# First expert layer read by one gather per tile instead of scattered rows, weight units reordered, in a four-layer kernel on one core

**Trace summary.** How to read it: one execution, slowest core, us unless ns; L and a number is a source line. 1 busy time by engine, 2 the same in 40 slices (tenths; PEclk the granted TensorE clock), 3 DMA queues, 4 the chain that set the end, 5 groups by cost and what they waited for, 6 DMA issues and landing times.

```text
span 553.3 us, 7943 instructions
## 1 busy us (share of the span) xinstructions
PE 440.8 (80%) x1902; PEld 285.9 (52%) x1903; DVE 457.0 (83%) x788; ACT 233.3 (42%) x445; POOL 202.3 (37%) x228
## 2 busy tenths in 40 slices
PE   0778400699999999984386999996899999999984
PEld 0555300355665555652273767763456655656553
DVE  4999889399999999986766799778799979998963
ACT  5111511244454444433452445555358856623221
POOL 4532047577444444424717455567200010000000
PEclk9988755699999999997557899997999999999989
DMA  7995012222111111104797233320000000000000
GB/s 259 432 432 245 0 48 95 58 77 76 38 38 41 45 47 38 38 28 143 253 326 290 77 95 107 117 77 10 1 0 0 1 1 1 9 12 17 9 9 20
DMA packets 23012, 49.94 MB, mean 90 GB/s; under 512 B 3313, under 2 KB 16369, under 8 KB 22225
## 3 DMA queue, kind: packets, MB, share of 16 engines
q1 hardware_dynamic: 18048, 37.79, 18.5%
q0 software_dynamic: 3792, 10.88, 6.6%
q10 hardware_dynamic: 1152, 1.05, 0.6%
HBM read 37.39 MB, written 12.32 MB: 90 GB/s over the span
## 4 chain that ended last, share of the span: by engine, by line
PE 46%; DVE 27%; issue 12%; POOL 8%; DMA 2%; ACT 2%; DVEq 1%; SPq 0%; POOLq 0%; ACTq 0%
PE psA L610 14%; PE psB L610 12%; PE psY L610 12%; PE psH L558 5%; POOL slots L449 3%; DVE acc L1217 3%; DVE later L1203 2%; DVE spare L1243 2%; DVE both_b L1445 2%; DVE big L1418 2%; POOL ek L470 2%; PE psX L558 2%; POOL v_cb L470 2%; POOL slots L485 1%; DVE later L1234 1%
## 5 line engine op out<-in xcount | busy, mean ns | idle before, releaser
L610 PE MATMUL psA<-big,xgT 128*128 (+3 forms) x220 | 86.4, 505 | 1.7 <-ACT xgT L919 1.6
L610 PE MATMUL psB<-big,xgT 128*128 (+3 forms) x220 | 82.1, 484 | 0.0
L610 PE MATMUL psY<-big,hT_b 128*128 (+3 forms) x280 | 67.2, 380 | 2.0 <-ACT hT_b L934 1.2
L610 PEld LDWEIGHTS psB<-big,xgT 128*128 128x128 f32 (+1 forms) x220 | 36.9, 168 | 36.2 <-issue 26.2
L610 PEld LDWEIGHTS psY<-big,hT_b 128*128 128x128 f32 (+1 forms) x280 | 50.4, 191 | 8.3 <-issue 1.5
L919 ACT ACTIVATE xgT<-psX 128x256 f32<-128x256 f32 (+1 forms) x55 | 20.8, 378 | 75.5 <-PE psX L558 75.5
L610 PEld LDWEIGHTS psA<-big,xgT 128*128 128x128 f32 (+1 forms) x220 | 34.5, 172 | 25.3 <-issue 16.2
L427 POOL TENSOR_TENSOR acc<-acc,ratio 128x256 f32<-128x256 f32 x21 | 20.8, 989 | 62.9 <-DVE acc L1211 62.9
L1217 DVE RECIPROCAL acc<-acc 128x256 f32<-128x256 f32 x24 | 41.8, 1740 | 0.5 <-POOL acc L427 0.5
L541 POOL TENSOR_TENSOR v_cb<-ek,ratio (+1 forms) x16 | 12.6, 801 | 80.3 <-ACT ek L1157 77.4
L1211 DVE TENSOR_TENSOR_SCAN acc<-decay,later,spare 128x256 f32<-128x256 f32 x48 | 33.4, 738 | 4.4 <-ACT spare L903 1.9
(11 more groups left out here) (262 smaller groups left out, 1032.8 us busy)
## 6 DMA issues: line engine op xcount, KB each, us to landing
big<-w_in SPq DMA_DIRECT2D x3, 4096.0 KB, 32.2
big<-w_in SPq DMA_DIRECT2D x6, 704.0 KB, 9.9
xg<-slots SPq DMA_DIRECT2D x31, 128.0 KB, 2.0
slots<-r SPq DMA_DIRECT2D x3, 1024.0 KB, 10.1
spare<-w3q_in POOLq DMA_DIRECT2D x12, 256.0 KB, 3.0
ys<-y_b SPq DMA_DIRECT2D x23, 128.0 KB, 1.7
big<-w_in SPq DMA_DIRECT2D x3, 768.0 KB, 11.5
big<-w_in SPq DMA_DIRECT2D x6, 352.0 KB, 4.1
```

What stands on the lines that cost most here:

```text
L610: mm = pe.matmul(ps, a, b, start=(i == 0), stop=(i == len(terms) - 1))
```

**Old kernel.**

| what | value |
|---|---|
| time, median of 3 runs | 557.2 us (556.69 to 557.42) |
| profiled execution: its own time, its span | 555.21 us, 553.3 us |
| mean granted TensorE clock | 0.901 of full speed |
| busy: PE, DVE, ACT, POOL | 80%, 83%, 42%, 37% |
| chain that ended last | PE 46%, DVE 27%, issue 12%, POOL 8% |

**Computes.**

```python
# x, side: (4, 256, 256), so 1024 tokens of 256 channels
base = sigmoid(x) * (nf + nb - ekv + euk*v) / max(df + db - ek + euk, 1e-8)   # scans forward and backward
x = x + L0_ffn(base)   # 8 experts of width 512, two experts per token, 23 tiles of 128 slots at most
x = x + L1_ffn(base)   # 8 experts of width 352, one per token with a capacity of 128, plus a shared expert
x = x + L2_ffn(base)   # width 704, fp8-rounded weights and activations, scales per row
x = x + L3_ffn(base)   # width 1024, fp8-rounded in blocks of 32
```

**Patch.**

- Layer 0: the rows are written once, in token order, to `c_rows0` behind one zero row. The map from token to slot is inverted: DVE makes two one-hot tables (offset in the tile, tile), TensorE multiplies them in 16 small matmuls, and the sum is the token of each slot. GpSimd then gathers each tile's 128 rows by one indirect DMA, in the loop. No slots are zeroed or scattered.
- The three early groups go: all 24 groups run in the tile loop, the first of them with tile 0, and DVE makes `ekv`, which GpSimd made before.
- Layer 2 units: DVE keeps the largest value, the scales and the two rounding steps; ScalarE divides, takes the absolute value and scales the result. The last of the five units is rounded after the first tile of results is added.
- Layer 3 units: each goes one tile earlier, unit 0 ahead of the layer 1 routing; its product and the load of the next units stand ahead of and between the layer 1 scatters. The three last units of layer 2 move forward as well, the last one into the layer 1 tiles.

```diff
-        slots0 = nc.dram_tensor("slots0", [T0 * P, CH], FP32, kind="Internal").ap()
+        c_rows0 = nc.dram_tensor("c_rows0", [1 + TOK, CH], FP32, kind="Internal").ap()
...
+        slot_ab = sb("slot_ab", [P, 2 * TILES], I32)
+        slot_a, slot_b = slot_ab[:, 0:TILES], slot_ab[:, TILES:2 * TILES]
+        tile_ab, offset_ab = (sb(n, [P, 2 * TILES], I32) for n in ("tile_ab", "offset_ab"))
+        token_of = sb("token_of", [P, T0], I32)
+        token_f = sb("token_f", [P, T0])
...
-            for i in range(0, T0, TILES):
-                n = min(TILES, T0 - i)
-                sp.dma_start(slots0[i * P:(i + n) * P, :].rearrange("(p r) c -> p (r c)", p=P), zeros[:, 0:n * CH])\
-                  .then_inc(zeros_put, 16)
+            sp.dma_start(c_rows0[0:1, :], zeros[0:1, 0:CH]).then_inc(c_rows_put, 16)
             sp.dma_start(slots1[0:TOK, :].rearrange("(p r) c -> p (r c)", p=P), zeros).then_inc(zeros_put, 16)
             for src, dst in ((w1_0_in, w1_0), (w3_0_in, w3_0), (w2_0_in, w2_0)):
                 sp.dma_start(dst, src).then_inc(ld_w0, 16)
...
-            sp.wait_ge(scattered0, 16 * 2 * TILES)
-            load_slots(S0, slots0, 0, None)
-            load_slots(S0, slots0, 1, 1)
+            for t in range(TILES):
+                sp.wait_ge(c_made, t + 1)
+                sp.dma_start(c_rows0[1 + t * P:1 + (t + 1) * P, :], c0[:, t, :]).then_inc(c_rows_put, 16)
             with sp.Fori(0, T0 - 2) as t:
-                load_slots(S0, slots0, t + 2, t + 2)
                 store_results(S0, ys0, t, t + 1)
...
-            pool.wait_ge(zeros_put, 16 * ((T0 + TILES - 1) // TILES + 1))
-            pool.wait_ge(routed, 1)
-            for t in range(TILES):
-                for slot in (slot_a, slot_b):
-                    pool.indirect_dma_start(
-                        out=slots0, out_offset=bass.IndirectOffsetOnAxis(ap=slot[:, t:t + 1].bitcast(U32), axis=0),
-                        in_=c0[:, t, :], in_offset=None).then_inc(scattered0, 16)
+            def gather_x0(t):
+
+                pool.indirect_dma_start(
+                    out=xg[:, :], out_offset=None, in_=c_rows0,
+                    in_offset=bass.IndirectOffsetOnAxis(ap=token_of[:, t:t + 1].bitcast(U32), axis=0))\
+                    .then_inc(S0.x_in, 16)
+
+            pool.wait_ge(c_rows_put, 16 * (1 + TILES))
+            pool.wait_ge(tokens_known, 1)
+            gather_x0(0)
+            pool.memset(ekv_z[:, :, TIME:TIME + 1], 0.0).then_inc(ekv_made, 1)
+            pool.wait_ge(S0.xT_ps, 1)
+            gather_x0(1)
+            pool.wait_ge(zeros_put, 16)
+            pool.wait_ge(idx2_set, 1)
             pool.wait_ge(euk_exp, EUK0 + KT)
-            pool.wait_ge(scattered0, 16 * 2 * TILES)
-            pool.memset(ekv_z[:, :, TIME:TIME + 1], 0.0).then_inc(ekv_made, 1)
-            pool.tensor_tensor(ekv_z[:, :, 0:TIME], ek, v_cb[:, :, :], ALU.mult).then_inc(ekv_made, 1)
-            pool.wait_ge(idx2_set, 1)
-            assert GROUPS - EARLY == U2
-            for g in range(EARLY, GROUPS):
-                add_own_terms(GROUPS + g, g, meanwhile=(2 * (g - EARLY), 2 * (g - EARLY) + 1))
+            for g in range(GROUPS):
+                pool.wait_ge(S0.xT_ps, g + 2)
+                gather_x0(g + 2)
+                add_own_terms(GROUPS + g, g, meanwhile=(2 * g, 2 * g + 1) if g < U2 else ())
             pool.wait_ge(euk_exp, EUK0 + (LAYERS - 1) * KT)
-            for layer in (2, 3):
-                with pool.Fori(0, GROUPS) as g:
-                    add_own_terms(layer * GROUPS + g, g)
+            for j in range(2 * GROUPS, LAYERS * GROUPS):
+                t = j - GROUPS + 2
+                if t < T0:
+                    pool.wait_ge(S0.xT_ps, t)
+                    gather_x0(t)
+                add_own_terms(j, j % GROUPS)
...
+            unit3_result(0, 0)
+            load_unit3(2, 0)
+            pool.wait_ge(routed, 2)
+            for t in range(TILES // 2):
+                scatter1(t)
+            unit3_result(1, 1)
+            load_unit3(3, 1)
+            for t in range(TILES // 2, TILES):
+                scatter1(t)
+
...
+                steps.enter(pair - 2, 1)
                 for i in range(2):
                     unit3_result(2 * pair + i - 2, i)
                     load_unit3(2 * pair + i, i)
-                c = bass.ds((pair - 1) * 2 * P, 2 * P)
-                split(gu2[:, :, c], gu2_rem[:, :, c]).then_inc(w2_split, 1)
-            steps.leave(U3 // 2 - 1)
+                split_unit2(pair - 1)
+            steps.leave(U3 // 2 - 2)
             unit3_result(U3 - 2, 0)
             gather2(GU2 - 1, last2, ld_last2)
             unit3_result(U3 - 1, 1)
...
+            pe.wait_ge(slots_placed, 1)
+            for i in range(2 * TILES):
+                if i == TILES:
+                    pe.wait_ge(slots_placed, 2)
+                mm = pe.matmul(psI[:, :, :], at_offset[:, i, :], row_in_tile[:, i, :, :],
+                               start=(i == 0), stop=(i == 2 * TILES - 1))
+            mm.then_inc(inverted, 1)
...
-            J0_ = GROUPS + EARLY
-            G0 = LAYERS * GROUPS - J0_
             step0(1, None, first=True)
             with pe.Fori(2, T0 - 1) as t:
-                step0(t, lambda: turn_group(t + J0_ - 2))
-            assert G0 == T0 - 2
-            step0(T0 - 1, lambda: turn_group(LAYERS * GROUPS - 1), last=True)
+                step0(t, lambda: turn_group(t + GROUPS - 2))
+            step0(T0 - 1, lambda: turn_group(T0 + GROUPS - 3), last=True)
             h_turn(S0, T0 - 1, h_b, F0)
             down(S0, T0 - 1, hT_b, F0, wd0(T0 - 1))
+            for j in range(T0 + GROUPS - 2, LAYERS * GROUPS):
+                turn_group(j)
...
+            turn_unit3(0)
+            step1(1, 0, 0, shared, 1, first=True)
...
+            step1(T1 - 1, 0, 0, shared_late, rest=2, last=True)
...
+            ROWS2 = [slice(r * CH, (r + 1) * CH) for r in range(2)]
+
+            def divide_unit2(u):
+
+                act.wait_ge(w2_scaled, u + 1)
+                for r, c in enumerate(ROWS2):
+                    q = 16 * (u % 2) + r
+                    act.activation(wt[u % 2][:, c], raw2[:, 2 * u + r, :], ACT.Copy, scale=qs[:, 2, q:q + 1])
+                    done = act.activation(w2_m[u % 2][:, c], raw2[:, 2 * u + r, :], ACT.Abs, scale=qs[:, 0, q:q + 1])
+                done.then_inc(wq_abs, 1)
+
+            def result_unit2(u):
+
+                act.wait_ge(w2_rounded, u + 1)
+                if u > 0:
+                    act.wait_ge(wq_turned, u)
+                for r, c in enumerate(ROWS2):
+                    q = 16 * (u % 2) + r
+                    done = act.activation(wq[:, c], wt[u % 2][:, c], ACT.Copy, scale=qs[:, 1, q:q + 1])
+                done.then_inc(wq_made, 1)
+
+            divide_unit2(0)
+            divide_unit2(1)
+            for u in range(U2 - 1):
+                result_unit2(u)
+                if u + 2 < U2:
+                    divide_unit2(u + 2)
                 keep_unit2(u)
...
+                if t == 0:
+                    result_unit2(U2 - 1)
+                    keep_unit2(U2 - 1)
...
             copy_x1(1)
+            abs_unit(U2, wt[0], wt_m)
...
-            def early_ekv(j):
...
-                    dve.wait_ge(bwd_scanned[0], j)
-                else:
-                    dve.wait_ge(fwd_scanned, 2 * j)
-                tt(scan_in[:, 0, :], ek[:, g, :], v_cb[:, g, :], ALU.mult).then_inc(scan_ready, 2)
...
-            def early_group(j, last):
-
-                dve.wait_ge(scan_ready, 2 * j + 2)
-                scan_forward(j, ek_z[:, j - GROUPS, :], scan_in_z[:, 0, :])
...
-                dve.wait_ge(bwd_scanned[1], j + 1)
-                tt(acc[:, 1, :], acc[:, 1, :], ratio[:, j, :], ALU.add).then_inc(own_den_added, 1)
-                dve.wait_ge(bwd_scanned[0], j + 1)
-                dve.wait_ge(own_ready, j + 1)
-                tt(acc[:, 0, :], acc[:, 0, :], own, ALU.add).then_inc(own_added, 1)
-                divide(j)
...
+                link(dve.tensor_copy(slot_ab[:, :], rs[:, 4:6, :].rearrange("p i t -> p (i t)")))
+                link(ts(offset_ab[:, :], slot_ab[:, :], P - 1, None, ALU.bitwise_and))
+                link(ts(tile_ab[:, :], slot_ab[:, :], P.bit_length() - 1, None, ALU.logical_shift_right))
+                for i in range(2):
+                    c = slice(i * TILES, (i + 1) * TILES)
+                    if i == 0:
+                        link(tt(in_tile[:, :, :],
+                                tile_ab[:, :].rearrange("p (s o) -> p s o", o=1).to_broadcast([P, 2 * TILES, T0]),
+                                tile_no[:, :].rearrange("p (o t) -> p o t", o=1).to_broadcast([P, 2 * TILES, T0]),
+                                ALU.is_equal))
+                        ts(row_in_tile[:, :, 0, :], in_tile[:, :, :], row_of[:, :], None, ALU.mult)
+                        for k in range(2):
```

(196 more changed lines are left out.)

59 lines of the change are left out of this document (21 added, 38 removed).

**Estimate beforehand.** Up to the layer 1 scatter, DVE (VectorE) was taken to bound the kernel. Gains of 8 us (combine), 3 (layer 1 wait) and 2 (last unit's transpose) summed to near 13, giving 544.5 us, range 535.5 to 554.

**After the run.** New time over old: 0.9859, so faster.

The changed kernel takes 549.24 us (median of 4 runs, 546.86 to 549.80) against 556.95 us (555.88 to 557.42) of the kernel before: a ratio of 0.9859 with a 95% interval of 0.9831 to 0.9888, or 7.7 us less. The prediction said 544.5 us, 535.5 to 554: the direction and the range were right, and the gain was put at 13 us where it was 7.7.

The account below looks back on a forecast made before the run.

Parts of the forecast that it names:

- First matmul near 84, first backward scan near 91, last near 239.5: Layer 0 loop: without 16 scatters the first matmul comes near 84 us, and 23 periods of 6.45 from 91 end at 239.5.
- The gathers of results can start near 245, a gain of about 10: End of layer 0: last tiles' results no longer follow the last group, so gathers start near 245 us, not 255.3.
- The sums end some 8 us earlier, thanks to ScalarE: Combine of layer 0 results, behind DVE's units at 269.7 us: division and scaling on ScalarE end it some 8 us earlier.
- The weight units one tile forward, about 3 us in layer 1 and 2 us ahead of layer 2: Layer 1: most of DVE's 6.0 us weight wait goes, 3 net; last unit's transpose leaves the chain before layer 2, 2 more.
- The gather on GpSimd stretches the period to 7.3 us, the way to a slower kernel: Layer 0 loop: gather between GpSimd's additions stretches the period from 6.45 us, adding 19, about 563 us; slower given 0.08.

**Why the gain was real and smaller than predicted.**

**The main cause.** With the gather alone (groups in the loop, no other part of the change) the kernel took 551.91 us against 557.01, 5.1 of the 7.7 us. Before, 16 scatters held the first expert tile until 102 us, and two expert tiles were left over behind the last wkv group: VectorE's units there were interleaved with two `h` steps (VectorE's product in each expert tile, 0.6 us each) and a 3.4 us wait for a ScalarE that served the last tile first. With the gather the first expert matmul starts at 85.8 us, the tiles keep ahead of the groups, and no expert matmul of layer 0 is left behind the last group (TensorE has only the turn of that group's result, then the units). The sums of expert results then end 4.9 us earlier: 3.9 us by these steps and the wait, and 1.0 us because the loop ends that much earlier. No run parts the gather from the move of the three early groups and of `ekv` that came with it. The division and scaling on ScalarE add about 3 us on top, 548.49 us for the two together (VectorE's units to the first sum take 17.2 us from the last group in place of 23.2, but the last unit's rounding and waits stretch the sums from 11.9 to 15.2 us). Without the gather the same move, with the weight units forward, cost 2.2 us (559.25): ScalarE's divisions stood behind the last expert tile and VectorE waited 5.2 us for them, so the first sum came no earlier, and the sums took longer all the same.

**First matmul near 84, first backward scan near 91, last near 239.5: near, the last in part by luck.** They came at 85.8, 93.6 and 238.9 us. The tables and the small matmuls took about 5.3 us where 6 were estimated: VectorE's first routing table, ahead of the work that was changed, was made at 69.3 us before and at 70.8 us after, the slots were known 3.9 us behind it before, and the tokens 9.2 us behind it after. Where stages are compared below, it is from that mark. The scans start 2.6 us later than foreseen, but the period of the loop came out at 6.32 us in the mean ((238.94 - 93.56) / 23) and not at 6.45, which takes back 3.0 us. Most steps take 6.36 us, four of the first five 6.20, and the last, which has no expert tile, 5.67.

**The gathers of results can start near 245, a gain of about 10: the time is right, the value is not.** They started at 243.9 us. But held back by 9 us they cost nothing that shows in the time (548.28 us); held back by 14.4 us they cost 5.1 us more than that (553.35). Their lead is a condition of the gain and not its size: VectorE and ScalarE set the pace of that stretch.

**The sums end some 8 us earlier, thanks to ScalarE: the size was right, the reason only in part.** From the mark the last sum ended 8.0 us earlier (204.3 against 212.3). Of that, 4.9 us come with the gather alone and 3 us with ScalarE. The gather with ScalarE and without the forward part took 548.49 us, 8.5 us less than before: this term of 8 held in the total time as well. That ScalarE's share and the leftover tiles would add up to 8 was not worked out, so the close match is partly luck.

**The weight units one tile forward, about 3 us in layer 1 and 2 us ahead of layer 2: this is the step that failed.** The part measured nothing: 548.49 us without it and 549.24 with it; with the units on VectorE, 551.91 without and 551.32 with. The prediction counted what leaves the wait, less the routing's wait for unit 0, and not what else comes to the path in its place.
- At layer 1's start, unit 0's rounding now stands ahead of the routing: the routing ends 1.5 us later from the mark than without the part. One product and one load stand between the scatters, and a split behind them. VectorE's wait for the load did not go, it moved one tile on and became 4.25 us in place of 6.0. From the mark it stands 6.4 us later for one tile of about 4.95 us, so the part is some 1.4 us behind there.
- Ahead of layer 2 the last unit's transpose does leave the chain. Another chain was close behind it in this trace. The part of the chain of waits of the kernel after that ends at the first layer 2 product:

```profile
355.72 3.84 DMA ys<-y_b
...
359.83 1.00 POOL big L551
...
369.37 0.95 POOL big L551
370.33 0.63 POOL ratio L517
...
371.61 0.73 POOL v_cb L573
...
374.24 1.51 DVE big L1470
375.77 1.37 DVE xg L1474
...
378.82 3.03 PE psA L642 x11
```

A store of 3.84 us, eight gathers of GpSimd from 359.8 to 370.3 us and two rounding steps of 1.5 and 1.4 us now end last; without the forward part these two steps took 0.52 and 0.51 us, and the last unit's transpose ended last. The two steps ran beside two GpSimd steps here:

```profile
374.21 1.25 POOL L517 TENSOR_TENSOR ratio<-big 128x640 f32<-128x640 f32 x1
375.54 1.32 POOL L518 TENSOR_TENSOR big<-ratio 128x640 bf16<-128x640 f32 x1
```

From the mark, the first transpose of x for layer 2 comes at 306.4 us both with the part and without. The stretched steps alone do not explain that: in the kernel with the gathers held to the second unit, which has the forward part too, they took 0.77 and 0.51 us, and the transpose came at 305.8 us, only 0.6 us earlier.

**The gather on GpSimd stretches the period to 7.3 us, the way to a slower kernel: it did not happen.** GpSimd had the room: in a later step of the loop it has one gather and still waits 2.1 us for VectorE's scan. The period fell to 6.32 us in the mean.

Together: 8 predicted and 8.5 measured for the gather with ScalarE, 5 predicted and nothing for the forward part. That is the 13 against the 7.7. Whether the forward part is slightly good or slightly bad stays open: its effect is smaller than the intervals.

**What to carry to other kernels.**

When a loop pairs two streams of work, look at which stream is left over at the end and whose queue its leftover stands in: here one stream started 16 us earlier, the loop ended only 1.0 us earlier, and the gain came because nothing of it was left between the last group and the next stage. An earlier start of one step is worth only what the step that ends last in that stage lets through; hold the step back on purpose to find its slack. Before a wait is counted as gain, name what its work will stand behind or in front of in the new order, and which chain is the next one to end.

**What the runs showed of the hardware.**

GpSimd's additions and VectorE's scans stretch each other, both in part. In the kernel after, the loop's first steps have three indirect DMAs of GpSimd ahead of its additions, so these run beside VectorE's `h` step and reciprocal; later they fall beside its scans. Timeline, a first step and a later one:

```profile
108.19 0.69 DVE L1264 TENSOR_TENSOR_SCAN later<-decay,ek 128x257 f32 x1 [0.24 <-DVE acc L1272]
108.80 0.67 DVE L1264 TENSOR_TENSOR_SCAN later<-decay,r 128x257 f32 x1
110.34 0.73 POOL L437 TENSOR_TENSOR spare<-ratio,v_cb 128x256 f32<-128x256 f32 x1
...
203.11 0.83 DVE L1264 TENSOR_TENSOR_SCAN later<-decay,ek 128x257 f32 x1 [0.23 <-DVE acc L1272]
203.35 1.11 POOL L437 TENSOR_TENSOR spare<-ratio,v_cb 128x256 f32<-128x256 f32 x1
203.87 1.15 DVE L1264 TENSOR_TENSOR_SCAN later<-decay,r 128x257 f32 x1
```

The two scans go from 0.69 and 0.67 to 0.83 and 1.15 us, the addition from 0.73 to 1.11 us, and the period from 6.20 to 6.36 us; the reciprocal, which has one input, takes 1.74 to 1.75 us either way. So the steps with more GpSimd work were the shorter ones; the trace shows the additions in another phase there, and no run here set that phase by itself. The Trainium skill, "SBUF — State Buffer", section "SBUF: two separate sides", says that a VectorE operation with two SBUF inputs and a GpSimd operation that reads SBUF share a port pair that the first one holds for its whole instruction, while the other blocks. The trace agrees on which operations suffer, and nearly on the size: each record grows by less than what was left of the other side's when it started. The addition starts 0.59 us before the first scan ends and grows by 0.38; the second scan starts 0.59 us before the addition ends and grows by 0.48. By that rule both would grow by 0.59 (an estimate).

GpSimd's indirect DMAs in a row occupy it for about 1.28 us each: 16 gathers take from 243.86 to 264.30 us. Busy time and gap: 0.95 and 0.30 us are the commonest values; single ones took up to 1.35 us.
